# One more period between routing and attention in a graph layer followed by routed attention

### What does this kernel compute?

```python
def gnn(feature, graph, weight, wq, wk):        # feature = layernorm(x)
    output = feature @ weight
    q, k = feature @ wq, feature @ wk
    alpha = einsum('bno,bmo->bnm', q, k)
    alpha = softmax(maximum(alpha, 0.0) * (graph != 0), axis=1)
    return einsum('bnm,bmo->bno', alpha, output)

def ffn(t, Wg, Wq, Wk, Wv, Wo):                 # t = layernorm(x), 16 heads of 32
    gate = sigmoid((t @ Wg)[..., 0])
    _, idx = top_k(gate, C)                     # C = 128 of 256
    attn_in = take_along_axis(t, idx[..., None], axis=1)
    q, k, v = attn_in @ Wq, attn_in @ Wk, attn_in @ Wv      # split into heads
    attn = softmax(einsum('bqhd,bkhd->bhqk', q, k) / sqrt(32))
    o = einsum('bhqk,bkhd->bqhd', attn, v) @ Wo
    return zeros.at[idx].set(o * gate_sel[..., None])

x = x + gnn(layernorm(x), adj, ...)
x = x + ffn(layernorm(x), ...)
```

### What was edited?

All attention parts move back by one period: period t now does the queries, keys and head scores of batch t-2, the exponentials and values of t-3 and the output of t-4, so that periods 0 and 1 hold the graph layer alone, and there are 35 periods in place of 34. `route` has rows for all 32 batches, and a batch's base is added to the row numbers. The routing of batches 0 to 2 is put off into the period after. The weights' bounds are found in other groups, those of Wq and Wk together, and the low halves of weights 3 to 6 are all made by GpSimd, at four places, instead of two by VectorE and two by GpSimd. The diff, cut to its core (first the scratch, groups and periods, then GpSimd, ScalarE, VectorE, TensorE):

```diff
-        route = [nc.dram_tensor(f"route{i}", [TOKENS, ROW], fp32).ap() for i in range(2)]
-        route_s = [r[0:PICKED, 0:DIM].bitcast(fp16) for r in route]
+        route = nc.dram_tensor("route", [BATCHES * TOKENS, ROW], fp32).ap()
...
-        WGROUPS = [(0, 2)] + [(i, i + 1) for i in range(2, NW)]
-        WCOLS = [(0, 2 * KC)] + [(2 * KC + i - 2, 2 * KC + i - 1) for i in range(2, NW)]
+        WGROUPS = [(0, 2), (2, 3), (3, 5), (5, 6), (6, 7)]
+        WCOLS = [(0, 2 * KC)] + [(2 * KC + lo - 2, 2 * KC + up - 2) for lo, up in WGROUPS[1:]]
...
             def part(t):
-                period(t, t // 2, t % 2, gnn=t < BATCHES, attn=1 <= t <= BATCHES, tail=2 <= t <= BATCHES + 1,
-                       late=3 <= t <= BATCHES + 1, past=t >= 4, nxt=t < BATCHES - 1)
+                period(t, t // 2, t % 2, gnn=t < BATCHES, attn=2 <= t <= BATCHES + 1, tail=3 <= t <= BATCHES + 2,
+                       late=4 <= t <= BATCHES + 2, past=t >= 5, nxt=t < BATCHES - 1)
 
             for t in range(6):
...
-            for t in range(BATCHES - 2, BATCHES + 4):
+            for t in range(BATCHES - 2, BATCHES + 5):
                 part(t)
...
+        def fifth(t):
+            return isinstance(t, int) and t == 4
+
+        def ranked_later(t):
+            return isinstance(t, int) and t <= 2
+
+        def ranks_older(t):
+            return isinstance(t, int) and 1 <= t <= 3
+
+        def closing(t):
+            return isinstance(t, int) and BATCHES <= t <= BATCHES + 1
+
         def draining(t):
-            return isinstance(t, int) and t == BATCHES
+            return isinstance(t, int) and t == BATCHES + 1
 
         def final(t):
-            return isinstance(t, int) and t == BATCHES + 1
+            return isinstance(t, int) and t == BATCHES + 2
 
...
+            def route_rows(b):
+                pool.wait_ge(rank_int_ready, b + 1)
+                pool.wait_ge(xn2_lo_ready, b * TC + TC)
+                if reused(b):
+                    pool.wait_ge(route_base_ready, b)
+                pool.tensor_tensor(rank_row[:, :], rank_int[:, :], route_base[:, :], ALU.add)\
+                    .then_inc(rank_row_ready, 1)
+                pool.drain()
+                for c in range(TC):
+                    pool.indirect_dma_start(route, bass.IndirectOffsetOnAxis(
+                        ap=rank_row[:, c:c + 1].bitcast(mybir.dt.uint32), axis=0), routed_row[:, c, :], None)\
+                        .then_inc(routed, 16)
+                pool.tensor_tensor(route_base[:, :], route_base[:, :], route_step[:, :], ALU.add)\
+                    .then_inc(route_base_ready, 1)
+
...
             def period(t, half, par, gnn, attn, tail, late, past, nxt):
-                g, f, h, p = t, t - 2, t - 3, t - 4
+                g, f, h, p = t, t - 3, t - 4, t - 5
                 if nxt:
                     inverse_std(0, g + 1, moments1_ready, var1_ready, rstd1_ready)
-                if second(t):
-                    weight_low(3)
+                if fifth(t):
+                    weight_low(6)
+                if third(t) or fourth(t):
+                    route_rows(g - 1)
+
...
                     output_low()
                 if tail and gnn:
                     e_low(f, 0)
+                if second(t):
+                    route_rows(g - 1)
+                    pool.wait_ge(alpha_lo_ready, g * TC + TC)
+                    weight_low(3)
                 if gnn:
                     inverse_std(1, g, moments2_ready, var2_ready, rstd2_ready)
                 if second(t):
-                    pool.wait_ge(xn2_ready, g * TC + TC)
+                    pool.wait_ge(z_ready, g * TC + TC)
+                    weight_low(4)
+                if third(t):
+                    pool.wait_ge(z_ready, g * TC + TC)
                     weight_low(5)
                 if tail and gnn:
                     pool.wait_ge(xn2_ready, g * TC + TC)
                     for i in range(1, GROUPS):
                         e_low(f, i)
-                if gnn:
-                    if tail:
-                        buf_f, half_f = slot(half, par, 2)
-                        pool.wait_ge(picked_loaded[buf_f], half_f * 16 + 16)
-                    pool.wait_ge(rank_int_ready, g + 1)
-                    pool.wait_ge(xn2_lo_ready, g * TC + TC)
-                    pool.tensor_tensor(rank_row[:, :], rank_int[:, :], route_base[:, :], ALU.add)\
-                        .then_inc(rank_row_ready, 1)
-                    pool.drain()
-                    for c in range(TC):
-                        pool.indirect_dma_start(route[par], bass.IndirectOffsetOnAxis(
-                            ap=rank_row[:, c:c + 1].bitcast(mybir.dt.uint32), axis=0), routed_row[:, c, :], None)\
-                            .then_inc(routed, 16)
+                if gnn and not ranked_later(t):
+                    route_rows(g)
 
             periods(period, pool.Fori)
 
...
                 if first(t):
                     for c in range(TC):
                         xn_high(c)
+                if gnn:
+                    high(y[0][:, 0, :], ps_y[0][:, :], y_psum, g * TC + 1, y_hi_ready)
                 if second(t):
-                    weight_high(4, 3)
-                if gnn and not first(t):
-                    high(y[0][:, 0, :], ps_y[0][:, :], y_psum, g * TC + 1, y_hi_ready)
+                    scale_weight(3, 2)
+                    for c in range(TC):
+                        xn_high(c)
                 if gnn:
                     act.wait_ge(al_bias_ready, g + 1)
                     for c in range(TC):
                         act.activation(al_exp[:, c, :], al_relu[:, c, :], ACT.Exp, bias=al_bias[:, c:c + 1],
                                        scale=unscale_alpha, accum_out=al_sum[:, c:c + 1]).then_inc(al_exp_ready, 1)
-                if first(t):
-                    high(y[0][:, 0, :], ps_y[0][:, :], y_psum, g * TC + 1, y_hi_ready)
                 if nxt and not first(t) and not second(t):
                     xn_high(0)
                 if gnn:
                     high(y[0][:, 1, :], ps_y[1][:, :], y_psum, g * TC + 2, y_hi_ready)
-                if first(t):
-                    scale_weight(3, 2)
+                if nxt and not first(t) and not second(t):
+                    xn_high(1)
+                if second(t):
                     scaled_weight_high(3, 1)
-                if second(t):
-                    xn_high(0)
-                if nxt and not first(t):
-                    xn_high(1)
+                    scale_weight(4, 2)
+                    scaled_weight_high(4, 2)
                 if tail and gnn:
                     for i in range(1, GROUPS):
                         e_high(f, i)
-                if second(t):
-                    scale_weight(5, 4)
-                    scaled_weight_high(5, 2)
                 if third(t):
-                    weight_high(6, 5)
+                    scale_weight(5, 3)
+                    scaled_weight_high(5, 3)
                 if attn:
                     high(q_t[0][:, :, :].rearrange("p k n -> p (k n)"), ps_q[:, :], q_psum, a + 1, q_hi_ready)
                 if gnn:
+                    if not first(t):
+                        act.wait_ge(routed, g * 32)
                     for c in range(TC):
                         act.wait_ge(xn2_ready, g * TC + c + 1)
                         act.activation(xn2_s[0][c], xn2[:, c, :], ACT.Copy).then_inc(xn2_hi_ready, 1)
                 if attn:
                     high(k_t[0][:, :, :].rearrange("p k n -> p (k n)"), ps_k[:, :], k_psum, a + 1, k_hi_ready)
-                if late and gnn:
+                if fourth(t):
+                    scale_weight(6, 4)
+                    scaled_weight_high(6, 4)
+                if late and not draining(t) and not final(t):
                     gated_projection(h, buf_h, half_h)
...
+                def ranks(b):
+                    dve.wait_ge(z_psum, b + 1)
+                    for c in range(TC):
+                        dve.scalar_tensor_tensor(out=cmp_junk[:, c, :], in0=ps_z[:, 0:TOKENS], scalar=z[c],
+                                                 in1=tie[:, c, :], op0=ALU.subtract, op1=ALU.is_gt,
+                                                 accum_out=rank[:, c:c + 1]).then_inc(rank_ready, 1)
+                    dve.wait_ge(rank_ready, b * TC + TC)
+                    dve.tensor_scalar(rank_int[:, :], rank[:, :], float(TOKENS - 1), None, ALU.min)\
+                        .then_inc(rank_int_ready, 1)
+
+                def rows_low(b):
+                    for c in range(TC):
+                        low(xn2_s[1][c], xn2[:, c, :], xn2_s[0][c], xn2_hi_ready, b * TC + c + 1,
+                            xn2_lo_ready)
+
...
                     xqk_low(0)
+                if nxt and not first(t) and not second(t):
+                    next_statistics()
+                if gnn:
+                    xqk_low(1)
                 if second(t):
-                    weight_scales(3)
```

(190 more changed lines are left out.)

28 lines of the change are left out of this document (15 added, 13 removed).

### Where does the old version spend its time?

The page is one execution under the profiler, slowest core; times in us unless marked ns, Lnnn a source line. Parts: engine busy times, 40 slices in busy tenths (PEclk is TensorE's granted clock), DMA queues, the critical chain, the costliest instruction groups (busy, mean ns, idle before and its releaser), DMA issues.

```text
span 986.7 us, 26722 instructions
## 1 busy us (share of the span) xinstructions
PE 940.2 (95%) x10006; PEld 656.0 (66%) x10006; DVE 800.3 (81%) x1930; ACT 588.0 (60%) x1771; POOL 509.1 (52%) x617
## 2 busy tenths in 40 slices
PE   8858899999999999999999999999999999999974
PEld 3526666767777667677776776777767767777652
DVE  6888888888888888888888888888888888888742
ACT  2335556667555566665555666655556666555563
POOL 1133456565655555546555555565555554656443
PEclk9989999999999999999999999999999999999997
DMA  8423566777777766666777656667766566685452
GB/s 301 139 62 87 140 132 147 127 151 154 153 168 160 147 144 127 142 153 150 169 160 147 144 124 144 154 150 169 160 147 144 122 146 154 151 169 129 96 99 43
DMA packets 307370, 140.68 MB, mean 143 GB/s; under 512 B 270848, under 2 KB 279040, under 8 KB 307328
## 3 DMA queue, kind: packets, MB, share of 16 engines
q1 hardware_dynamic: 297024, 113.84, 51.4%
q0 software_dynamic: 9728, 25.24, 11.0%
q10 hardware_dynamic: 576, 1.05, 0.3%
HBM read 32.80 MB, written 42.01 MB: 76 GB/s over the span
## 4 chain that ended last, share of the span: by engine, by line
PE 88%; DVE 7%; issue 2%; POOL 1%; DMA 1%; ACT 0%; POOLq 0%; DVEq 0%
PE bank L1082 81%; PE bank L1217 3%; PE bank L1185 2%; PE bank L1109 1%; DVE z_junk L1023 1%; PE bank L1187 1%; DVE w_max L757 1%; PE bank L1178 1%; DVE stats L804 1%; DVE w_lo L749 1%; DVE x_mid L1011 0%; DVE xn L814 0%; DMA route<-routed_row,rank_row 0%; PE bank L1115 0%; POOL out L512 0%
## 5 line engine op out<-in xcount | busy, mean ns | idle before, releaser
L598 ACT ACTIVATE e<-bank,s_bias,unscale 128x128 f32<-128x128 f32 x512 | 229.1, 499 | 58.6 <-DVE s_bias L874 58.6
L468 POOL TENSOR_TENSOR e_s<-e,e_s 128x512 f16<-128x512 f32 x124 | 163.7, 1340 | 36.1 <-DVE xn L814 35.5
L1082 PE MATMUL bank<-sel_t,w_hi 128*128 128x128 f16 x2048 | 156.5, 219 | 2.0 <-DMA sel_t<-route 2.0
L1082 PEld LDWEIGHTS bank<-sel_t,w_hi 128*128 128x128 f16 x2048 | 126.7, 98 | 10.2 <-DMA sel_t<-route 2.5
L598 ACT ACTIVATION_READ_ACCUMULATOR e<-bank,s_bias,unscale 128x1 f32 x512 | 126.3, 247 | 0.0
L520 POOL TENSOR_TENSOR xn_s_lo<-xn,xn_s_hi 128x512 f16<-128x512 f32 x62 | 70.2, 1149 | 96.5 <-DVE alpha_lo L749 85.1
L557 ACT ACTIVATE q_t_hi<-bank 128x512 f16<-128x512 f32 x32 | 19.1, 597 | 154.6 <-PE bank L1082 154.6
L1082 PE MATMUL bank<-sel_t,w_lo 128*128 128x128 f16 x1024 | 98.9, 219 | 0.0
L870 DVE TENSOR_REDUCE s_max<-bank 128x4 f32<-128x512 f32 x128 | 87.6, 684 | 1.0 <-PE bank L1217 1.0
L452 POOL TENSOR_TENSOR var_eps<-moments,eps 128x2 f32<-128x2 f32 x64 | 12.3, 193 | 144.5 <-DVE moments L809 144.4
L545 POOL DMA_INDIRECT route<-routed_row,rank_row x64 | 64.9, 1015 | 38.9 <-issue 38.9
(11 more groups left out here) (146 smaller groups left out, 2263.3 us busy)
## 6 DMA issues: line engine op xcount, KB each, us to landing
x_in<-in_x SPq DMA_DIRECT2D x32, 512.0 KB, 4.7
out<-x_mid SPq DMA_DIRECT2D x32, 512.0 KB, 3.4
adj_in<-in_adj_t SPq DMA_DIRECT2D x32, 256.0 KB, 2.7
e_t<-e_s SPq DMA_TRANSPOSE x124
w_raw<-in_gnn_wk_t ACTq DMA_DIRECT2D x4, 256.0 KB, 5.1
w_raw<-in_gnn_wq_t SPq DMA_DIRECT2D x4, 256.0 KB, 4.8
w_raw<-in_gnn_w SPq DMA_DIRECT2D x1, 1024.0 KB, 10.5
w_raw<-in_wq SPq DMA_DIRECT2D x1, 1024.0 KB, 11.3
```

The costliest lines, as they stand in the source:

```text
L468: pool.tensor_tensor(e_s[1][:, i, :], e[:, i, :, :].rearrange("p k n -> p (k n)"), e_s[0][:, i, :], ALU.subtract).then_inc(e_lo_ready, 1)
L598: last = act.activation(e[:, i, j, :], ps_scores[i][:, j * P:j * P + P], ACT.Exp, bias=s_bias[:, h:h + 1], scale=unscale_scores, accum_out ...
L1082: last = pe.matmul(dst, lhs(l, k), rhs(r, k), start=(n == 0 and k == 0), stop=(n == 2 and k == steps - 1))
```

### What were the times without the change?

| | |
|---|---|
| time, median of 3 | 988.37 us |
| profiled execution, its time | 988.49 us |
| its span | 986.7 us |
| granted TensorE clock, mean | 0.984 |
| PE busy | 940.2 us (95%) |
| DVE busy | 800.3 us (81%) |
| ACT busy | 588.0 us (60%) |
| POOL busy | 509.1 us (52%) |
| chain that ended last | PE 88%, DVE 7%, issue 2% |
| DVE busy from 50 to 60 us, from 60 to 70 us | 9.63 us, 9.43 us |
| z_junk instruction of DVE, mean of 64 | 1194 ns |

### Did it help?

Run time went up by 1.7%.

| | before | after |
|---|---|---|
| time, median | 989.14 us (4 runs) | 1006.76 us (4 runs, 1005.14 to 1007.67) |
| ratio to before, 95% interval | | 1.0174 [1.0149, 1.0199] |
| profiled execution, its time | 988.49 us | 1007.67 us |
| its span | 986.7 us | 1005.9 us |
| granted TensorE clock, mean | 0.984 | 0.970 |

The work is nearly the same; TensorE's busy time grows by 6.5 us at a lower mean clock, for nearly the same number of matmuls (10006 and 10003 in the two traces). The question is where the span grew by 19.2 us. The ends of the periods answer it. These rows are the timeline of PE of the kernel after (start us, us, engine, line, operation, count); they answer to the earlier trace rows. The first is the end of the messages of period 0, the second that of period 1, and each of the others is the last head scores of its period (2, 3, 31, 32 and 33).

A forecast was written before the change was run, and what follows sets the result against it. TensorE bounds the steady part (busy 95% of the span). 24 + 33 + 18 = 75.0 against 42.4 + 28.3 = 70.7 us replaced: +4.3, about 1 back, so some 3 more: 991.5 us, range 983 to 1000.

The forecast's parts named there:

- the middle stays: Steady periods: 29 periods of 28.3 us each stay as they are, since the change takes no matmul away.
- the ramp gains: Ramp: the second period falls from 42.4 to about 24 us, and the third takes 33 us.
- the drain pays: Drain: the chain is one period longer, about 18 us, with about 1 us back from the last batch's routing.
- The second period falls from 42.4 to about 24 us: Ramp: without queries, keys, head scores and VectorE's 5.5 us weight low half, about 24 us instead of 42.4.
- The third period takes 33 us: Ramp: graph and first queries, keys and head scores wait for VectorE's tail, near two GpSimd halves of 4.3 us: 33 us.
- The fourth and fifth cost the same as the old third and fourth: After the ramp's third period: these two correspond to the old third and fourth and should cost the same.
- The slower-side case of the prediction: GpSimd halves hold VectorE full length: third period 36 us, next two 2 us more each, 998.5 us; slower: chance 0.37.
- The new period without graph work costs about 18 us: Drain: one more period without graph work, about 18 us, read from the old one's 18.2 us, exponentials included.
- The last batch's routing no longer delays the drain: Drain: the last batch's routing stops delaying it, which gives back about 1 us.

### Why was the prediction wrong?

The forecast was 991.5 us, no clear change, with a range of 983 to 1000; 1006.8 were measured, against 989.1 for the kernel before in the same runs. Its plan was right (the middle stays, the ramp gains, the drain pays), and its term for the drain was half of what it should have been.

**The main cause.** The added period without graph work took 34.4 us, where the like period of the kernel before takes 18.2. In it SyncE's queue stood until 938.3 us on a small load that waited for a scatter of GpSimd; the transpose of the attention output, behind that load, was issued 10 us after its data was ready, and TensorE waited 12.1 us in one piece for it, with the head scores and all that needs them behind. With that load moved behind the transpose (and one of the next period behind another transpose), TensorE waited 2.7 us, the added period took 24.2 us and the kernel 996.2 us instead of 1006.8: 10.6 of the 17.6 us of the slowdown. With the load given a tile of its own, so that it waits for nothing, and the output's halves made earlier, it took 994.2 us: 12.6 of the 17.6 us.

Point by point:

- *The middle stays at 28.3 us a period.* Right: from the end of period 3 to that of period 31 the periods of the kernel before took 28.2 us each, and from the end of period 4 to that of 31 those of the kernel after took 28.2 us. No stall there was new.
- *The second period falls from 42.4 to about 24 us.* Right: 23.6 us. Queries, keys and head scores are gone from it, and so is the low half of a weight on VectorE that took 5.5 us.
- *The third period takes 33 us, held up by VectorE and by the low halves of weights that GpSimd makes in 4.1 us each.* Wrong, for the better: 29.3 us. The halves do hold up VectorE, but only some of its instructions, and those that ran beside the first three halves were mostly of the other kind (below).
- *The fourth and fifth cost the same as the old third and fourth.* The fourth did (29.4 against 29.7 us). The fifth took 32.7 us against 30.1: GpSimd's last low half, at 131.8 us, ran beside VectorE's normalisation, which took 4.68 us in place of 1.00, and TensorE's messages then waited 2.9 us. The slower-side case of the prediction had the halves hold up VectorE in three periods; it came true in this one.
- *The gain of the ramp.* Together with a first period that ended 2.1 us earlier, which the forecast did not have, the graph work was done 16.9 us before that of the kernel before, 3.2 us better than the 13.7 that the forecast's sum had (a second period of 24 and a third of 33 us in place of 42.4 and 28.3).
- *The new period without graph work costs about 18 us, as the one before did.* This is the step that failed: 34.4 us. The like period of the kernel before was the draining one, written in its own form: head scores ahead of the projection, and no load waiting for a scatter ahead of the transposes (`o_s` ready at 949.5 us was turned at 949.9). The new period is neither that form nor the full one: it projects before the head scores, as in the full periods, but turns `o_s` last, as in the drain. In a full period the turning of `o_s` is issued before those of `e_s`; the diff leaves the condition `t < BATCHES` on it as it was, while it moved the draining period to `BATCHES + 1`; that condition was changed alone in no run. The forecast carried the duration of one period over to another that has other waits in it.
- *The last batch's routing no longer delays the drain, about 1 us back.* It did not show: the last two periods took 53.3 us against 51.5. TensorE's 2.0 us wait for the routed rows (`sel_t`) was gone, but the queries in that place waited 4.8 us for the exponentials.

With the load in its own tile and the output's halves earlier, the added period cost 20.1 us, two more than forecast, and the kernel took 994.2 us, 2.7 above the forecast. So the trade as such is near the forecast's small loss: in that run the ramp gave 17.7 us, and the added period and a slower end took 23.2. That it comes so near is in part luck, as two misses cancel: the forecast had 13.7 us from the ramp and 17 for the drain.

The Trainium skill, "DMA: Bandwidth & Descriptors", section "Anatomy of one DMA — SWDGE (gpsimd) path", says that DMA engines do not wait on semaphores and that any such wait happens on the issuing sequencer before dispatch. The trace of the kernel after agrees for SyncE: the load and the four transposes behind it appear from 938.3 us on, one after the other, though the data of the transposes was ready by 932.5.

### What carries over to other kernels?

When a software pipeline gets a stage longer, the period that is added at the end is a new one, with a mixture of conditions that no period had before. Write down for it, engine by engine, what each in-order queue issues and what each issue waits for; its cost can't be read off a period of the old drain. A DMA queue is a program like any other: put an issue that waits for a slow completion behind those on which the next stage hangs, or give it a buffer of its own.

### What did the runs show of the hardware?

**GpSimd holds up some VectorE instructions and not others.** Of the four weight halves that GpSimd makes in the kernel after, 4.1 us each (4.1 to 4.4 us in the kernel before), here are the third and the last in the timeline of POOL, and what VectorE did beside them:

```profile
91.87 4.06 POOL L477 TENSOR_TENSOR w_lo<-w_raw,w_hi 128x2048 f16<-128x2048 f32 x1 [2.34 <-DVE z_junk L1066]
131.83 4.06 POOL L477 TENSOR_TENSOR w_lo<-w_raw,w_hi 128x2048 f16<-128x2048 f32 x1
```

```profile
91.71 0.68 DVE L780 TENSOR_TENSOR q_t_lo<-bank,q_t_hi 128x512 f16<-128x512 f32 x1
92.31 0.68 DVE L780 TENSOR_TENSOR k_t_lo<-bank,k_t_hi 128x512 f16<-128x512 f32 x1
...
93.55 2.40 DVE L1074 SCALAR_TENSOR_TENSOR unscale<-w_pow 128x1 f32<-128x1 f32 x1
...
131.95 4.68 DVE L847 TENSOR_SCALAR xn<-x_in,moments,rstd 128x512 f32<-128x512 f32 x2 [0.47 <-POOL rstd L472]
```

The two subtractions with one operand in PSUM took their usual 0.68 us, and the statistics of one SBUF tensor beside the other halves their usual 0.69. A one-element instruction on two SBUF operands took 2.40 us in place of 0.15, until the half was over, and two normalisations from SBUF to SBUF took 4.68 us in place of 1.00. In the kernel before, a `z_junk` of 4.55 us in place of 0.69, with two SBUF tensors beside such a half, is of the same kind, and so is VectorE's own low half of 5.47 us, which took 2.35 for another weight with no GpSimd instruction beside it. The Trainium skill, "GPSIMD Engine Reference", section "1. Specifications", says that GpSimd's SBUF interfaces are shared with VectorE, with contention for instructions that read two SBUF inputs or run in a two-port mode; these rows agree. The practical reading: a GpSimd pass of 4 us cost VectorE nothing beside instructions with an operand in PSUM, and up to nearly its full length (2.25 to 3.86 us) beside those with two SBUF operands and the normalisation.

**GpSimd's drain behind indirect DMAs.** With the scatter moved to the front of the period, GpSimd stood 3.41 us at the `drain` in its program right behind two indirect DMAs (3.19 us where the load was moved too); in the kernel after, 10 us behind them, 0.32 us. The rows name no releaser; that it is the drain is argued from the program, where the only other wait is for a store that was done long before. It took back part of what the earlier scatter gained.

**The clock after a wait.** Where TensorE had stood 12.1 us, the next 5.2 us of matmuls ran at a granted clock of 0.50 (1.87 us for four). Where it had stood 0.9 us, with the load in its own tile, the same matmuls took 1.02 to 1.03 us for four and were done in 2.8 us. The long wait cost its own length and some 2.4 us more. Where it had stood 2.7 us, with the load behind the transpose, the first four took 1.02 us and the last four 1.91, at a granted clock of 0.50.
